# A self-attention layer's second half in another order: key tiles interleaved, staging places kept, a group's steps set apart

### What does this kernel compute?

```python
def _L1_conv_ref(x, gamma):        # _L3_conv_ref is the same
    xs = x.reshape(B, C, h, R, w, R).transpose(0, 1, 3, 5, 2, 4).reshape(B, C * R * R, h, w)
    q = xs.reshape(B, C * R * R, hw)
    energy = jnp.einsum('bci,bcj->bij', q, q)
    d = jnp.sqrt(jnp.diagonal(energy, axis1=1, axis2=2))
    energy = energy / (d[:, :, None] * d[:, None, :])
    attn = jax.nn.softmax(energy, axis=-1)
    out = jnp.einsum('bcj,bij->bci', q, attn).reshape(B, C * R * R, h, w)
    out = gamma * out + xs
...
def _L2_conv_ref(pair, ...):
    left = pair @ W_left + b_left
    right = pair @ W_right + b_right
    gate = jax.nn.sigmoid(pair @ W_gate + b_gate)
    left = left + (pair @ W_eq + b_eq)
    right_sum = jnp.sum(right, axis=2, keepdims=True)
    out = left * right_sum * gate
    out = out @ W_out + b_out
    return _layer_norm(out + pair, ln_scale, ln_bias)
```

### What was edited?

The second half's key tiles come in the order 0, 1, 8, 2, 3, 9, 4, 5, 10, 6, 7, 11, 12 to 15, so that the four steps with twelve energy matmuls (tiles 8 to 11) stand at steps 18, 21, 24 and 27 and not at 24 to 27; the slots in which turned blocks are staged are the same. `behind` gives the step at which given tiles are done. Steps without energy matmuls take no place in the turns of the PSUM pairs. The group's chunks start at steps 6, 8, 10, 12, 14, 17, 20, 23, its `lg` and `pt` go ahead of the product and all its `oo` behind it. `qt` is at 22, 28, 30, `z` at 28, `rd` at 30 and the row sums at 30.

```diff
--- before.py
+++ after.py
@@ -113,11 +113,13 @@
 NT = NL * PER
 
 
-BLOCKS = [(0, 2, 3, 1), (0, 1, 2, 3)]
+BLOCKS = [(0, 2, 3, 1)]
 MIRRORED = {(1, 0), (0, 2), (1, 2), (0, 3), (1, 3), (3, 2)}
 
 KEPT = (2, 3)
 KEPT_SLOT = 4
+
+SECOND = [0, 1, 8, 2, 3, 9, 4, 5, 10, 6, 7, 11, 12, 13, 14, 15]
 
 
 TURNED = [(0, 1), (2, 0), (2, 1), (3, 0), (3, 1)]
@@ -138,7 +140,12 @@
 def tile_of(n):
 
     ih, k = n // KT % 2, n % KT
-    return n // PER, ih, BLOCKS[ih][k // TILES] * TILES + k % TILES
+    return n // PER, ih, SECOND[k] if ih else BLOCKS[0][k // TILES] * TILES + k % TILES
+
+
+def behind(y, js):
+
+    return PER * y + KT + max(SECOND.index(j) for j in js) + 1
 
 
 def first_layer(b):
@@ -178,8 +185,9 @@
 
 
 QUARTERS = [(0, 1), (2,), (3,)]
-L2_START = [6, 8, 10, 12, 14, 23, 25, 27]
-OUT_STEP = [10, 12, 14, 16, 18, 26, 28, 30, 31]
+L2_START = [6, 8, 10, 12, 14, 17, 20, 23]
+QT_STEP = [22, 28, 30]
+OUT_STEP = [9, 11, 13, 15, 17, 20, 23, 26, 27]
 
 
 def halves_of(i):
@@ -194,11 +202,15 @@
     if 1 <= y < NL:
         items += [("rd", y, 1)] if t == 0 else [("qt", y, 3)] if t == 2 else [("rd", y, 2)] if t == 4 else []
     if y + 1 < NL:
-        items += [("qt", y + 1, (t - 23) // 3)] if t in (23, 26) else [("rd", y + 1, 0)] if t == 28 else []
+        items += [("rd", y + 1, 0)] if t == 30 else []
+    if y < NL and t == 28:
+        items.append(("z", y, 0))
     if y < NL and hosted(y) is not None:
-        items += [("ra", hosted(y), 0)] if t == 5 else [("rb", hosted(y), 0)] if t == 6 else []
-        if t in OUT_STEP and not KT <= t < PER - 1:
-            items.append(("oo", hosted(y), OUT_STEP.index(t)))
+        items += [("ra", hosted(y), 0)] if t == 5 else []
+        if t - 1 in L2_START:
+            items.append(("lg", hosted(y), L2_START.index(t - 1)))
+        if t in L2_START:
+            items.append(("pt", hosted(y), L2_START.index(t)))
     return items
 
 
@@ -208,17 +220,12 @@
     items = []
     if y >= 1 and t == 2:
         items.append(("z", y - 1, 1))
-    if y < NL and t == 24:
-        items.append(("z", y, 0))
     if y < NL and hosted(y) is not None:
-        if t in OUT_STEP and KT <= t < PER - 1:
+        items += [("rb", hosted(y), 0)] if t == 5 else []
+        if t in OUT_STEP:
             items.append(("oo", hosted(y), OUT_STEP.index(t)))
-        if t - 1 in L2_START:
-            items.append(("lg", hosted(y), L2_START.index(t - 1)))
-        if t in L2_START:
-            items.append(("pt", hosted(y), L2_START.index(t)))
-    if y + 1 < NL and t == 30:
-        items.append(("qt", y + 1, 2))
+    if y + 1 < NL and t in QT_STEP:
+        items.append(("qt", y + 1, QT_STEP.index(t)))
     return items
 
 
@@ -226,7 +233,7 @@
 
     order = []
     for n in range(NT + 3):
-        order += ([("e", 0, n)] if n < NT else []) + turns_first(n) + turns_last(n)
+        order += ([("e", 0, n)] if n < NT and on_tensor(n) else []) + turns_first(n) + turns_last(n)
     return order
 
 
@@ -469,9 +476,9 @@
                 sp.wait_ge(S["turn_done"], turned_upto(PER * y + (3, 7, 7, 11, 11)[k]))
 
                 if k == 0 and y >= 1:
-                    sp.wait_ge(S["p_ready"], PER * (y - 1) + KT + 8)
+                    sp.wait_ge(S["p_ready"], behind(y - 1, range(4, 8)))
                 elif k == 1 and y >= 1:
-                    sp.wait_ge(S["p_ready"], PER * (y - 1) + KT + 4)
+                    sp.wait_ge(S["p_ready"], behind(y - 1, range(4)))
                 elif k in (2, 3):
                     sp.wait_ge(mirror_sent[k - 1], TURNED_STEP * (y + 1))
                 elif k == 4:
@@ -812,6 +819,8 @@
 
             def energy(n):
                 y, ih, j = tile_of(n)
+                if not on_tensor(n):
+                    return
                 pair = pair_free(("e", 0, n))
                 if ih == 0 and j in (0, 8, 12):
                     for part in ("xnl_pool", "xnl_dve"):
@@ -821,7 +830,7 @@
                     if turned(n, q) is not None:
                         continue
                     if (J, Q) in MIRRORED:
-                        pe.wait_ge(S["kept_done"], kept_upto(PER * y + KT + 11))
+                        pe.wait_ge(S["kept_done"], kept_upto(behind(y, range(8, 12)) - 1))
                         for t in range(TILES):
                             last = tr(psum[:, pair + q, t * P:(t + 1) * P], slots[:, KEPT_SLOT, t, (j % TILES) * P:(j % TILES + 1) * P], ident[:])
                         continue
@@ -829,8 +838,7 @@
                     for r in range(R):
                         last = three(psum[:, pair + q, :], XNH[:, r, j * P:(j + 1) * P], XNL[:, r, j * P:(j + 1) * P],
                                      XNH[:, r, i0:i0 + CHUNK], XNL[:, r, i0:i0 + CHUNK], r == 0, r == 1)
-                if on_tensor(n):
-                    last.then_inc(S["e_mm"], 1)
+                last.then_inc(S["e_mm"], 1)
 
             def apply(n):
                 y, ih, j = tile_of(n)
@@ -979,7 +987,7 @@
 
                 act.wait_ge(S["qt_mm"], 8 * y + kk + 1)
                 if y >= 1:
-                    act.wait_ge(S["ap_mm"], PER * (y - 1) + KT + 2 * kk + 2)
+                    act.wait_ge(S["ap_mm"], behind(y - 1, (2 * kk, 2 * kk + 1)))
                 src = psum[:, bank, :].rearrange("p (k i) -> p k i", k=2)
                 a(QTh[:, 2 * kk:2 * kk + 2, :], src, ACT.Copy).then_inc(S["qth_ready"], 1)
                 for k in range(2):
@@ -995,8 +1003,6 @@
 
             def exponential(n):
                 y, ih, j = tile_of(n)
-                pair = PAIR["e", 0, n]
-                act.wait_ge(S["e_mm"], energies_upto(n))
                 if n >= 2:
                     act.wait_ge(S["pl_ready"], n - 1)
                     if kept_upto(n - 2):
@@ -1011,6 +1017,8 @@
                     a(pexp[:, n % 2].rearrange("p (q t i) -> p q t i", q=2, t=TILES), slots[:, first:first + 2, :, cols], ACT.Copy,
                       accum_out=zsum[:, ih, j:j + 1]).then_inc(S["p_ready"], 1)
                     return
+                pair = PAIR["e", 0, n]
+                act.wait_ge(S["e_mm"], energies_upto(n))
                 if turned(n, 0) is not None:
                     a(pexp[:, n % 2, 0:CHUNK].rearrange("p (t i) -> p t i", t=TILES), slots[:, TURNED_TO[turned(n, 0)], :, cols], ACT.Copy,
                       accum_out=zsum[:, 2, j:j + 1])
@@ -1143,7 +1151,7 @@
                     exponential_high(n)
                 for item in turns_last(n):
                     turn(item)
-                for kind, b, f in turns_last(n - 1):
+                for kind, b, f in turns_first(n):
                     if kind == "lg":
                         gated_high(b, f)
 
@@ -1226,7 +1234,7 @@
                 gcol = G1 if LAYERS[y][0] == 1 else G3
                 n = 4 * (2 * y + i)
                 gz_ = gz[:, 8 * i:8 * i + 8]
-                dve.wait_ge(S["p_ready"], PER * y + KT + 8 * (i + 1))
+                dve.wait_ge(S["p_ready"], behind(y, range(8 * i, 8 * i + 8)))
                 tt(gz_, zsum[:, 0, 8 * i:8 * i + 8], zsum[:, 1, 8 * i:8 * i + 8], ALU.add).then_inc(S["gz_step"], 1)
                 dve.wait_ge(S["gz_step"], n + 1)
                 tt(gz_, gz_, zsum[:, 2, 8 * i:8 * i + 8], ALU.add).then_inc(S["gz_step"], 1)
@@ -1274,9 +1282,9 @@
                     elif k == 0:
                         dve.wait_ge(S["e_mm"], energies_upto(PER * y - 1))
                     elif k == 1:
-                        dve.wait_ge(S["p_ready"], PER * (y - 1) + KT + 8)
+                        dve.wait_ge(S["p_ready"], behind(y - 1, range(4, 8)))
                     elif k == 2:
-                        dve.wait_ge(S["p_ready"], PER * (y - 1) + KT + 4)
+                        dve.wait_ge(S["p_ready"], behind(y - 1, range(4)))
                     elif k == 3:
                         dve.wait_ge(S["x_pool"], 4 * y)
                         dve.wait_ge(S["x_dve"], 4 * y)
@@ -1474,6 +1482,8 @@
                 y, t = divmod(n, PER)
                 if t == 0 and y >= 1:
                     scale_factors(y - 1, 1)
+                if t == 27 and y < NL:
+                    scale_factors(y, 0)
                 for item in turns_first(n):
                     turn(item)
                 if n % KT == 1 and n > 1:
@@ -1486,9 +1496,7 @@
                     pixels_out(NG - 1)
                 for item in turns_last(n):
                     turn(item)
-                if t == 23 and y < NL:
-                    scale_factors(y, 0)
-                if t == 26 and y < NL and LAYERS[y][0] == 1:
+                if t == 30 and y < NL and LAYERS[y][0] == 1:
                     sum_rows(y, 0)
                 if t == 2 and y < NL and hosted(y) is not None:
                     sum_rows(y - 1, 1)
```

### Where does the old version spend its time?

How to read it: one execution, slowest core, us unless ns; L and a number is a source line. 1 busy time by engine, 2 the same in 40 slices (tenths; PEclk the granted TensorE clock), 3 DMA queues, 4 the chain that set the end, 5 groups by cost and what they waited for, 6 DMA issues and landing times. The chain is left out here.

```text
span 2674.9 us, 34005 instructions
## 1 busy us (share of the span) xinstructions
PE 2542.3 (95%) x12580; PEld 1811.9 (68%) x12584; DVE 1452.1 (54%) x2307; ACT 1233.1 (46%) x2022; POOL 447.1 (17%) x415
## 2 busy tenths in 40 slices
PE   8999999999999999988999989989999998998998
PEld 7765556555665556545788768768787876776776
DVE  3356524563455624566456676665454655755743
ACT  3233443344334442345464644654655555545553
POOL 3110011010110010001011341340110213412401
PEclk9999999999999999988999999999999999999999
DMA  3000000000000000300402202205233041031141
GB/s 95 20 24 12 25 24 25 24 13 24 24 25 18 11 17 17 79 5 13 74 6 43 37 1 45 35 17 95 48 67 60 2 63 17 4 61 32 24 71 32
DMA packets 428930, 88.71 MB, mean 33 GB/s; under 512 B 343008, under 2 KB 428768, under 8 KB 428768
## 3 DMA queue, kind: packets, MB, share of 16 engines
q1 hardware_dynamic: 428768, 86.55, 16.2%
HBM read 27.78 MB, written 16.78 MB: 17 GB/s over the span
## 5 line engine op out<-in xcount | busy, mean ns | idle before, releaser
L1483 DVE TENSOR_TENSOR pg<-pexp,pg 128x1024 fp32r<-128x1024 f32 x256 | 318.6, 1245 | 500.5 <-ACT pg L1031 500.5
L1199 DVE TENSOR_REDUCE mpart<-psum 128x2 f32<-128x1024 f32 (+1 forms) x288 | 335.9, 1166 | 372.1 <-PE psum L626 295.9
L975 ACT ACTIVATE prob<-psum 128x1024 f32<-128x1024 f32 (+1 forms) x288 | 282.3, 983 | 441.0 <-PE psum L658 306.5
L519 PE MATMUL psum<-pg,t_planes 128*128 128x512 f32 x1024 | 412.1, 402 | 19.5 <-DVE stash L1294 18.0
L1031 ACT ACTIVATE pg<-pexp 128x1024 fp32r<-128x1024 f32 x256 | 271.7, 1061 | 330.1 <-PE psum L521 329.1
L520 PE MATMUL psum<-pg,t_planes 128*128 128x512 f32 x1024 | 406.2, 397 | 0.0
L521 PE MATMUL psum<-pg,t_planes 128*128 128x512 f32 x1024 | 406.1, 397 | 0.0
L519 PE MATMUL psum<-xn_planes 128*128 128x512 f32 x640 | 260.5, 407 | 18.0 <-DVE stash L1246 10.4
L519 PE MATMUL psum<-planes,w2h 128*128 128x512 f32 x576 | 261.4, 454 | 0.0
L521 PE MATMUL psum<-xn_planes 128*128 128x512 f32 x640 | 253.0, 395 | 0.0
L520 PE MATMUL psum<-xn_planes 128*128 128x512 f32 x640 | 252.8, 395 | 0.0
(11 more groups left out here) (231 smaller groups left out, 4124.6 us busy)
## 6 DMA issues: line engine op xcount, KB each, us to landing
kept<-kept SPq DMA_DIRECT2D x496, 64.0 KB, 2.3
kept<-stash SPq DMA_DIRECT2D x144, 64.0 KB, 2.3
xin<-in_x SPq DMA_DIRECT2D x32, 256.0 KB, 3.1
obuf<-in_x SPq DMA_DIRECT2D x32, 256.0 KB, 2.8
after_layer<-obuf SPq DMA_DIRECT2D x32, 256.0 KB, 2.2
xt_a<-after_layer SPq DMA_DIRECT2D x4, 1024.0 KB, 8.1
xt_b<-after_layer SPq DMA_DIRECT2D x4, 1024.0 KB, 10.2
out_x<-xt_a SPq DMA_DIRECT2D x16, 256.0 KB, 3.1
```

The source lines that it names most:

```text
L519: mm(o, wh, xh, start=start, stop=False)
L975: a(prob[:, e % 4, :, w0:], psum[:, exp_bank(g, i):exp_bank(g, i) + 2, w0:], ACT.Exp).then_inc(S["exp_done"], 1)
L1199: red(mpart[:, 2 * tp:2 * tp + 2, kc], psum[:, bank:bank + 2, 0:width], AX.X, ALU.max).then_inc(S["s_drained"], 1)
L1483: tt(Pl[:, n % 2], pexp[:, n % 2], Ph[:, n % 2].bitcast(F32), ALU.subtract).then_inc(S["pl_ready"], 1)
```

### What were the times without the change?

| | |
|---|---|
| time, median of 3 runs | 2674.69 us (2669.87 to 2683.46) |
| the profiled execution: time, span | 2676.69 us, 2674.9 us |
| TensorE matmul busy | 2542.3 us, 95% |
| TensorE weight loads busy | 1811.9 us, 68% |
| VectorE busy | 1452.1 us, 54% |
| ScalarE busy | 1233.1 us, 46% |
| GpSimd busy | 447.1 us, 17% |
| granted TensorE clock, mean | 0.986 of full speed |

### Did it help?

Faster: a run takes 2.5% less time than it did.

The changed kernel took 2609.16 us (median of 4 runs, 2605.95 to 2616.24) against 2677.11 us; the ratio is 0.9751, 95% interval 0.9717 to 0.9785, so about 67 us less. The profiled execution has a span of 2605.1 us against 2674.9.

What follows compares the result with a forecast made beforehand. TensorE was taken to set the pace where the change acts, with holes. Terms of 15, 8 and 12 us off sum to 35; 6 given back leaves 29 us off: 2646 us, range 2625 to 2672.

Steps and rivals of the forecast that it cites:

- The sums' change of halves: Steps 16 to 23: twelve energy matmuls ahead of the new half's first product take 15 us off 18.0 us of waits.
- The scaled sums: At step 28 a product stands between scale transposes and the banks' next user: 8 us off the 10.4 us wait.
- The kept tiles: At their transposes, 11.3 us of waits stay, since step 28 still follows the last kept tile at once.
- The group: Waits around the group's steps, 7.7 us for ug among them, lose about 12 us over four middle layers when spread out.
- The price: Normalising moves from step 28 to 30 and must end before the next layer's first energy: 6 us given back.
- The strongest way to the other side: First energy waits 5.8 us at all seven borders, 40 us on, no gain: 2715 us; half hidden, 2695 us.

### Why the prediction had the way right and the size wrong

The forecast was 2646 us, 29 us off, range 2625 to 2672; it is 2609, about 67 us off. TensorE sets the pace in the attention layers, and the gain is time in which it no longer waits, for VectorE above all, as predicted. That is the main cause, and this is its size. From the first copy of the finished sums to `stash` to the last, 63.8 us less, TensorE stands still for 20.1 us where it was 67.8, which is 47.7 us; and the granted clock lacks 0.0 us to full speed where it lacked 10.2. Of the last 6 us an estimate covers 4: there are 27 waits for 51, matmuls start 0.23 us apart and are drawn 0.40 us long, so a wait costs about 0.17 us more than the profile calls idle, 24 x 0.17 = 4 us.

Three steps failed. The waits at the transposes of the kept tiles, 11.3 us, were said to stay and went to nothing. The half-rate clock behind long waits, 10.2 us, had no term. The price of 6 us for normalising later did not come. The forecast's other terms came near in sum, 35 us predicted and 35.2 measured (18.0 at the stash copy, 10.4 less 4.2 new at the scaled sums, 11.0 at the group), but in good part for other reasons than those given, so that is luck.

- *The sums' change of halves.* Predicted: with twelve energy matmuls ahead of the new half's first product, 15 of the 18.0 us of waits for the stash copy go. All 18.0 went. With the tile order alone put back, the wait returned in the four layers without a group, 1.7 us each, and in no layer with one. In the layers with a group it had been 2.9 us, since a norm stood in VectorE's queue ahead of the copy; with the order, chunk steps and bank turns of before but the other moves kept, all eight waits together were 7.6 us. So the larger part of this term, 10.4 us, came with the moves, which the sum had put down to the order; that its size came near was luck.
- *The scaled sums.* Before, TensorE's next energy waited 10.4 us in four layers for VectorE to scale the first half's sums; predicted: 8 of it goes. All 10.4 went, but 4.2 us came at the transposes of the scales just ahead, 1.05 us in each of the four layers. What the step left out is the clock. Before, TensorE stood still for 2.59 us until 1541.21 us, and then ran at half rate:

```profile
1541.21 0.51 PE L519 MATMUL psum<-xn_planes 128*128 128x512 f32 x1 [2.59 <-DVE stash L1246]
```
```profile
1541.00:1543.00 2.00, 1.79 (x5) 1.48 (x6) 2.00 (x3) 0.00 (x0) 0.98 (x1) 0.69 0.01 4
1543.00:1545.00 2.00, 2.00 (x6) 1.54 (x5) 1.48 (x3) 0.00 (x0) 0.00 (x0) 0.50 0.04 8
```

  Six matmuls in 2 us at 0.50, which is 1.2 GHz, where there are about nine at 2.4 GHz. Such a stretch lost 1.7 us, and there were six: one behind each of the four waits for the scaled sums (6.8 us) and one behind two of the four waits of 2.9 us for the stash copy (3.4 us), 10.2 us in none of the forecast's terms. After, no wait in the layers is longer than 1.8 us, and from 1260 us to the last stash copy the clock is at 1.00 throughout. The Trainium skill, in TensorE: Matmul & The Clock Gate, under "What's actually happening", has these as the two states that the activity of TensorE switches between; the windows here agree.
- *The kept tiles.* Predicted: the 11.3 us at their transposes stay, since the copy of the last kept tile still stands one step ahead of them. Wrong: they went to nothing with that order unchanged. The row said "issue", a releaser that the profile doesn't name, and I put GpSimd's copy there. That copy had ended at 1563.71 us, and the trace of before had the true one:

```profile
1575.65 0.68 DVE L1311 TENSOR_TENSOR xt_a<-psum,xt_a 128x512 f32<-128x512 f32 x1
```
```profile
1576.43 0.63 PE L826 MATMUL psum<-ident,kept 128*128 128x128 f32 x4 [1.79 <-issue]
```

  The transposes start 0.1 us after VectorE has read the banks for the group's norm (1575.65 + 0.68 = 1576.33), whose item stands two places before them in the turns; all eight of these waits end so. With the last three chunks put back at steps 23 to 27 and nothing else, 9.8 us of it came back. So this term belonged to the layer's crowded end, which the change spreads.
- *The group.* Predicted: the waits around the group's steps lose 12 us over four layers, 7.7 us at `ug` among them. Also there, and only in the layers with a group, were the waits that end with `t_planes` (11.6 us) and `tl` (4.2), 23.5 us with `ug`; after, 1.1 and 1.8 us are left at these places, and 9.6 us are new at the group's transposes in the first half, where the 7.7 us at `ug` had stood. That is 11.0 us less, near the 12, but from waits that the sum did not name. With the last three chunks' steps alone put back the kernel took 2636.19 us, 24 us over by the ratios. The four second halves with a group lost 52 us in all, the terms above included: 36.7 us in which TensorE stood still and 10.2 us of clock.
- *The PSUM turns.* The forecast's sum has no term for the places that steps without matmuls no longer take. Alone in the kernel before they were worth nothing (1.0001, 0.999 to 1.0012); taken out of the changed kernel they cost 22 us, as TensorE then waited 3.54 us in each of four layers for the position transposes' banks (14.1 us), and the clock, at 0.50 behind three of the four waits, lacked 8.5 us.
- *The price.* Predicted: 6 us given back, as normalising stands two steps nearer to the next layer's first energy. It cost nothing there in the changed kernel: no energy matmul waits at a border, and the waits at the spreading of the norms are 1.8 us in four, where they were 4.2. That rests on the chunks' steps: with the last three put back and the rest kept, the waits at that place are 10.5 us. The strongest way to the other side, 5.8 us at each border, did not come. A new wait did, 9.6 us in eight, elsewhere: in the first half, at the group's transposes ahead of the product.

VectorE ends the longest one, at 1469.93 us, again by reading the banks of the item two places ahead, a chunk's output:

```profile
1469.28 0.65 DVE L1319 TENSOR_TENSOR xt_a<-psum,xt_a 128x512 f32<-128x512 f32 x1
```
```profile
1470.03 0.63 PE L778 MATMUL psum<-ident,xt_a 128*128 128x128 f32 x4 [1.79 <-issue]
```

It stands, with the same 9.6 us, in every run that keeps the moves, whatever else is put back, and in neither kernel without them; so it is the price of setting the group's parts on the other side of the product, the only move in the steps where it stands.

Taken from the changed kernel one at a time, the tile order is worth 21 us, the chunks' steps 26 and the bank turns 22 between the first and the last stash copy; that is 69 us from 64, before the moves are counted. From the other end: the moves alone give 8.5 us (12 by the ratio, 0.9955), the bank turns on top 23.8, the chunks' steps 10.2, the order 21.2; with the order ahead of the steps it is 5.2 and 26.2. The parts need each other. The runs show why for the bank turns, which pay only where a chunk stands right behind the position transposes; for the others it is argued, not shown, that each puts work into a place that another has emptied, as neither the order nor the chunks' steps was tried alone in the kernel before. How the 8.5 us of the moves divide between `z`, `qt`, `rd` and the group's sides was not tried.

### What carries over to other kernels?

When items take turns on two pairs of banks, look for the reader of the item two places ahead before you believe the name in a wait's row, above all where the row says "issue"; if that reader ends 0.1 us before the wait does, each time, it is the likely cause. Size a change of schedule by all the time that the pacing engine stands still in the stretch (here 47.2 of 402.8 us in the second halves with a group), add the half-rate clock behind its long waits, and don't price each part alone: one that measures 1.0001 by itself was worth 22 us among the others. The Trainium skill says in Perfetto Trace Analysis, under "Optimization Strategies", to work on the engines that hold the matmul engine up; here that took no faster instruction, only another place for it, as VectorE's busy time stayed at 1452 to 1457 us.

### What was not expected of the hardware?

The length of a wait alone did not say whether the clock falls behind it. In the kernel before, each of the four waits of 2.59 us was followed by a stretch at 0.50, but of the four of 2.9 us only two: one of 2.94 us at 1508.79 us left the granted clock at 1.00, and the same wait a layer later was followed by windows of 10 us at 0.95 and 0.88. With the tile order put back, two of four waits of 2.31 us were followed by one. With the bank turns put back, of four waits of 3.54 us two were followed by some 7 us at 0.50, one by half of that and one by none. Where the clock fell, the price of the wait at TensorE lay between its own length and twice that: 1.7 us more behind the 2.6 us one (10 us at a mean of 0.83), about 3 behind the first 3.54 us one.
